# Fused norm, linear attention and 32-expert layer: larger output stores, SiLU read from PSUM, one more attention tile in the form by row

### What is the reference?

```python
xn = layernorm(x)
out = x + linear_attention(xn) + ffn(xn)         # the ffn returns xn + its experts' sum

# linear attention, causal, per head
q, k = (elu(q) + 1) * D**-0.5, elu(k) + 1
num[l] = q[l] @ sum_{m<=l} k[m] v[m]^T ;  den[l] = q[l] . sum_{m<=l} k[m]
att = (num / max(den, 1e-6)) @ W_out.T

# experts, t = rmsnorm(xn)
w, idx = softmax(top_k(t @ gate_w.T + gate_b, 4))
h1  = t @ w1[e].T + b1[e]
glu, lin = min(h1[..., ::2], 7), clip(h1[..., 1::2], -7, 7)
y_e = (glu * sigmoid(1.702 * glu) * (lin + 1)) @ w2[e].T
ffn = xn + sum_e w_e * (y_e + b2[e])
```

### Which lines change?

- The outputs of four pairs (eight 128-row tiles) go out in one DMA, from two buffers of four pairs each. A partition's piece is 8 rows of 512 bytes instead of 2, so that the rows of `expert_out` lie in another order, and the index `gidx` is worked out with shifts and masks.
- SiLU reads its input from PSUM, with no `min` before it; the bound is put on its result, `min(silu, SILU_MAX)`. The gate half and the linear half now lie in different PSUM banks with semaphores of their own; VectorE clips only the linear half, 256 columns instead of 512. The sizes of the bounds are unchanged.
- ScalarE reads 20 instead of 24 entries of the expert table for a body, and VectorE 12 instead of 16.
- `BY_ROW` goes from 2 to 3.
- The preparation and the store of the bias row are moved to a later place of the first stage.

```diff
-BY_ROW = 2
+BY_ROW = 3
+SILU_MAX = LIMIT * ALPHA / (1.0 + math.exp(-LIMIT * ALPHA))
...
-        gate_lin = pair("gate_lin", [P, 2, 2 * FT])
+        lin = pair("lin", [P, 2 * FT])
...
-        yo = pair("yo", [P, 2 * E], n=BUFS)
+        yos = [sb("yo", [P, 2 * BUFS * E])[:], goh[:, :, :].rearrange("p c n -> p (c n)")]
+        yo = [yos[q // BUFS][:, q % BUFS * 2 * E:(q % BUFS + 1) * 2 * E] for q in range(BODY)]
...
-            def store_rows(g, i, q):
-                sp.wait_ge(y_ready, ready(i * BODY + (g * NT + q)))
-                sp.dma_start(yd[g][ds(i * (BODY * 2 * FT) + q * 2 * FT, 2 * FT), :].rearrange("(p s) e -> p (s e)", p=P),
-                             yo[q % BUFS][:]).then_inc(y_stored[q % BUFS], 16)
+            def store_rows(g, i, b):
+                q = b * BUFS
+                sp.wait_ge(y_ready, ready(i * BODY + (g * NT + q + BUFS - 1)))
+                sp.dma_start(yd[g][ds(i * (BODY * 2 * FT) + q * 2 * FT, BUFS * 2 * FT), :].rearrange("(p s) e -> p (s e)", p=P),
+                             yos[b]).then_inc(y_stored[b], 16)
...
                     for q in range(BODY):
                         load_rows(g, i + 1, rows, q)
-                        store_rows(g, i, q)
+                        if q % BUFS == BUFS - 1:
+                            store_rows(g, i, q // BUFS)
...
             def swish(n, q):
-                act.wait_ge(up_ready, n + 1)
+                act.wait_ge(g_done, n + 1)
                 act.wait_ge(h_ready, since(n, 1))
-                act.activation(silu[q % 2][:], gate_lin[q % 2][:, 0, :], ACT.Silu, scale=ALPHA).then_inc(silu_ready, 1)
+                act.activation(silu[q % 2][:], GLB[q % 2][:, 0:2 * FT], ACT.Silu, scale=ALPHA).then_inc(silu_ready, 1)
...
-                at = experts(n, BODY + 2 * AHEAD)
+                out = experts(n, BODY)
+                second = seconds(n + 2 * AHEAD, BODY // 2 - (AHEAD // 2 if last else 0))
...
-                pe.wait_ge(up_ready, since(n, 1))
-                for h in range(2):
-                    for c in range(2):
-                        m = pe.matmul(GLB[q % 2][:, (2 * c + h) * FT:(2 * c + h + 1) * FT],
+                for c, (B, emptied, done) in enumerate(((GLB, silu_ready, g_done), (LNB, lin_ready, l_done))):
+                    pe.wait_ge(emptied, since(n, 1))
+                    for h in range(2):
+                        m = pe.matmul(B[q % 2][:, h * FT:(h + 1) * FT],
                                       wslot[q % BUFS][:, h * WROW + c * FF:h * WROW + (c + 1) * FF],
                                       xT[q % BUFS][:, h * FT:(h + 1) * FT], start=True, stop=True)
-                m.then_inc(up_done, 1)
+                    m.then_inc(done, 1)
...
-                TT(gate_lin[u][:, :, :], GLB[u].rearrange("p (c r) -> p c r", c=2),
-                   limit[:].unsqueeze(2).broadcast_to([P, 2, 2 * FT]), ALU.min).then_inc(up_ready, 1)
+                TS(lin[u][:], LNB[u][:, 0:2 * FT], 1.0 - LIMIT, 1.0 + LIMIT, ALU.max, ALU.min).then_inc(lin_ready, 1)
...
-                STT(hid[u][:], gate_lin[u][:, 1, :], 1.0 - LIMIT, silu[u][:], ALU.max, ALU.mult).then_inc(h_ready, 1)
+                STT(hid[u][:], silu[u][:], SILU_MAX, lin[u][:], ALU.min, ALU.mult).then_inc(h_ready, 1)
```

More of the change, by code:

```diff
@@ L12 @@
+import math
 from contextlib import ExitStack
@@ L107, in build @@
         b1s = sb("b1s", [NE, 2 * FF])
-        limit = sb("limit", [P, 2])
         T = SEQS * TPS
@@ L125, in build @@
         ek = pair("ek", [P, 2, TPS * TOPK])
-        oh = pair("oh", [P, TPS * TOPK, NE])
+        ohs = sb("oh", [P, SLOTS * TPS * TOPK, NE])
+        oh = [ohs[:, u * TPS * TOPK:(u + 1) * TPS * TOPK, :] for u in range(SLOTS)]
         goh = sb("goh", [P, SLOTS * TPS * TOPK, NE])
@@ L144, in build @@
         gsum = sb("gsum", [P, T * TOPK])
+        line, spot_in, tile_in = (goh[:, i * 8:(i + 1) * 8, :].rearrange("p c n -> p (c n)").bitcast(I32) for i in range(3))
         ones_e = sb("ones_e", [P, NE])
@@ L179, in build @@
         TB, GB, CTB, RB = bank, [kvb[:, 0, :], kvb[:, 1, :]], bank4, [ob[:, 0, :], ob[:, 1, :]]
-        XTB, GLB, YB = bank, [kvb[:, 0, :], kvb[:, 1, :]], [ob[:, 0, :], ob[:, 1, :]]
-        WB = [*GLB, *bank4]
+        XTB, GLB, LNB, YB = bank, [kvb[:, 0, :], kvb[:, 1, :]], bank4, [ob[:, 0, :], ob[:, 1, :]]
+        WB = [*GLB, *LNB]
         QB, CB, AB = bank[0], bank[1], bank4
@@ L204, in build @@
         xs_loaded = [sem(f"xs_loaded{q}") for q in range(BODY)]
-        ft_done, xT_ready, w_ready, w2nd_ready, up_done = sems("ft_done xT_ready w_ready w2nd_ready up_done")
-        up_ready, silu_ready = sems("up_ready silu_ready")
+        ft_done, xT_ready, w_ready, w2nd_ready, g_done, l_done = sems("ft_done xT_ready w_ready w2nd_ready g_done l_done")
+        lin_ready, silu_ready = sems("lin_ready silu_ready")
         h_ready, y_done, y_ready = sems("h_ready y_done y_ready")
-        y_stored = [sem(f"y_stored{q}") for q in range(BUFS)]
+        y_stored = [sem(f"y_stored{b}") for b in range(2)]
         xc_loaded = [sem(f"xc_loaded{u}") for u in range(2)]
@@ L293, in _ @@
                     sp.sem_inc(landed, 16)
-            for q in range(BUFS):
-                sp.sem_inc(y_stored[q], 16)
+            for b in range(2):
+                sp.sem_inc(y_stored[b], 16)
             part = SEQS // XLOADS
@@ L310, in _ @@
                 sp.dma_start(xs[g][NE * SEG:NE * SEG + FT, :], zeros[:]).then_inc(dummy_done, 16)
-            sp.wait_ge(bias_ready, 1)
-            sp.dma_start(b1_row, b1s[:]).then_inc(b1_kept, 16)
             def store_xc(s, u):
@@ L320, in _ @@
                     store_xc(i * 2 + u, u)
+            sp.wait_ge(bias_ready, 1)
+            sp.dma_start(b1_row, b1s[:]).then_inc(b1_kept, 16)
             sp.wait_ge(pads_ready, 1)
@@ L363, in _ @@
                         load_rows(g, i + 1, rows, q)
-                        store_rows(g, i, q)
+                        if q % BUFS == BUFS - 1:
+                            store_rows(g, i, q // BUFS)
                 if g < GROUPS - 1:
-                    for q in range(BODY):
-                        store_rows(g, BODIES - 1, q)
+                    for b in range(2):
+                        store_rows(g, BODIES - 1, b)
             def load_xn(s, u):
@@ L388, in _ @@
                 load_combine(s, s)
-            for q in range(BODY):
-                store_rows(GROUPS - 1, BODIES - 1, q)
+            for b in range(2):
+                store_rows(GROUPS - 1, BODIES - 1, b)
             load_xn(2, 0)
@@ L426, in _ @@
                 if pair_of % (GSEQ // 2) == 0:
-                    for q in range(BUFS):
-                        pool.wait_ge(y_stored[q], 16 * (NT // BUFS * (g + 1) + 1))
+                    for b in range(2):
+                        pool.wait_ge(y_stored[b], 16 * (BODIES * (g + 1) + 1))
                 for k in range(TOPK):
@@ L536, in rows_in @@
                 act.wait_ge(ft_done, n + 1)
-                act.wait_ge(up_done, since(n, BUFS - 1))
+                act.wait_ge(l_done, since(n, BUFS - 1))
                 act.activation(xT[q % BUFS][:], XTB[q % 2][:, 0:2 * FT], ACT.Copy).then_inc(xT_ready, 1)
             def swish(n, q):
-                act.wait_ge(up_ready, n + 1)
+                act.wait_ge(g_done, n + 1)
                 act.wait_ge(h_ready, since(n, 1))
-                act.activation(silu[q % 2][:], gate_lin[q % 2][:, 0, :], ACT.Silu, scale=ALPHA).then_inc(silu_ready, 1)
+                act.activation(silu[q % 2][:], GLB[q % 2][:, 0:2 * FT], ACT.Silu, scale=ALPHA).then_inc(silu_ready, 1)
             def rows_out(n, q, es, stored):
                 act.wait_ge(y_done, n + 1)
-                act.wait_ge(y_stored[q % BUFS], stored)
+                if stored is not None:
+                    act.wait_ge(y_stored[q // BUFS], stored)
                 for h in range(2):
-                    m = act.activation(yo[q % BUFS][:, h * E:(h + 1) * E], YB[q % 2][:, h * E:(h + 1) * E], ACT.Copy,
+                    m = act.activation(yo[q][:, h * E:(h + 1) * E], YB[q % 2][:, h * E:(h + 1) * E], ACT.Copy,
                                        scale=xin[q][:, ds(es[h] + (h * ROW + E), 1)])
@@ L554, in experts, with seconds, buffer_free @@
             def experts(n, count):
-                at = table(etab[0:1, ds(n * 2, 2 * count)], mybir.EngineType.Activation, NE - 1)
-                return {i - AHEAD: at[2 * i:2 * i + 2] for i in range(count)}
+                return table(etab[0:1, ds(n * 2, 2 * count)], mybir.EngineType.Activation, NE - 1)
+            def seconds(n, count):
+                return table(etab[0:1, ds(n * 2 + 3, 4 * count - 3, 4)], mybir.EngineType.Activation, NE - 1)
+            def buffer_free(g, i, q):
+                return i * 16 + 16 * (g * BODIES + 1) if q % BUFS == 0 else None
             def tiles(g, i, first=False, last=False):
                 n = i * BODY + g * NT
-                at = experts(n, BODY + 2 * AHEAD)
+                out = experts(n, BODY)
```

(61 more changed lines are left out.)

### What does the profiler show before the change?

One profiled execution on the slowest core, in us unless ns is written; L12 is line 12 of the kernel. 1 busy time (PEld: TensorE's weight loads), 2 busy tenths in 40 slices (PEclk: granted clock), 3 DMA queues, 4 the chain that ended last, 5 costly groups with the idle time before them and its releaser, 6 DMA issues.

```text
span 896.0 us, 19591 instructions
## 1 busy us (share of the span) xinstructions
PE 690.2 (77%) x4778; PEld 588.8 (66%) x4778; DVE 685.1 (76%) x1763; ACT 402.2 (45%) x1115; POOL 625.2 (70%) x516
## 2 busy tenths in 40 slices
PE   0324444700998988968888987999999999999996
PEld 0324343300887877867877876787878888887775
DVE  2789999970777777746777875788888888888885
ACT  0748788310776767746766767112112211111110
POOL 0067777777777777768888888888787887878200
PEclk9999999965999999979999999899999999999999
DMA  8512244522667677658878888233343333323200
GB/s 287 239 66 111 107 151 171 189 89 96 192 209 216 204 216 212 198 135 175 188 169 184 177 181 188 36 48 62 76 67 88 64 66 69 62 76 59 41 27 24
DMA packets 139031, 116.83 MB, mean 130 GB/s; under 512 B 18320, under 2 KB 127344, under 8 KB 138864
## 3 DMA queue, kind: packets, MB, share of 16 engines
q1 hardware_dynamic: 97008, 78.63, 29.7%
q0 software_dynamic: 41984, 37.78, 20.0%
HBM read 59.52 MB, written 56.82 MB: 130 GB/s over the span
## 4 chain that ended last, share of the span: by engine, by line
PE 41%; DVE 16%; issue 11%; SPq 9%; POOL 7%; DMA 6%; ACT 6%; DVEq 3%; ACTq 1%; POOLq 0%
PE bank L787 7%; POOL expert_rows L418 7%; PE ob L812 6%; PE kvb L715 5%; DMA xin<-expert_rows 5%; SPq L335 4%; PE bank L790 3%; DVE gate_lin L1146 3%; PE kvb L760 3%; PE bank L770 2%; SPq L244 2%; ACT xn L457 2%; PE ob L724 2%; PE bank L704 2%; PE ob L799 2%
## 5 line engine op out<-in xcount | busy, mean ns | idle before, releaser
L443 POOL DMA_INDIRECT xres<-expert_out,gidx x192 | 304.0, 1583 | 62.8 <-issue 58.2
L418 POOL DMA_INDIRECT expert_rows<-xr,sidx x256 | 252.8, 987 | 128.1 <-issue 80.5
L1146 DVE TENSOR_TENSOR gate_lin<-kvb,limit 128x512 f32<-128x512 f32 x160 | 110.7, 692 | 109.2 <-PE kvb L715 88.9
L715 PE MATMUL kvb<-xT,wslot 128*128 128x128 f32 x1280 | 175.3, 281 | 0.2
L715 PEld LDWEIGHTS kvb<-xT,wslot 128*128 128x128 f32 x1280 | 158.1, 194 | 4.3 <-issue 0.7
L724 PE MATMUL ob<-wslot,hid 128*128 128x128 f32 x640 | 107.5, 290 | 19.2 <-DVE hid L1155 17.0
L704 PE MATMUL bank<-cst,xin 128*128 128x128 f32 x320 | 66.3, 290 | 60.9 <-issue 40.0
L1216 DVE TENSOR_TENSOR xr<-bank,xr 128x512 f32<-128x512 f32 x128 | 87.3, 682 | 29.7 <-PE bank L787 29.2
L724 PEld LDWEIGHTS ob<-wslot,hid 128*128 128x128 f32 x640 | 83.7, 190 | 33.4 <-DVE hid L1155 32.3
L550 ACT ACTIVATE yo<-ob,xin 128x128 f32<-128x128 f32 x320 | 97.7, 356 | 3.1 <-PE ob L724 2.0
L544 ACT ACTIVATE silu<-gate_lin 128x256 f32<-128x256 f32 x160 | 66.6, 416 | 68.8 <-DVE gate_lin L1146 67.2
(11 more groups left out here) (160 smaller groups left out, 1181.9 us busy)
## 6 DMA issues: line engine op xcount, KB each, us to landing
xin<-expert_rows SPq DMA_DIRECT2D x320, 80.0 KB
expert_out<-yo SPq DMA_DIRECT2D x160, 128.0 KB
W<-weights SPq DMA_DIRECT2D x1, 6144.0 KB, 18.0
expert_rows<-zeros SPq DMA_DIRECT2D x66, 80.0 KB, 17.3
spill<-xc SPq DMA_DIRECT2D x16, 320.0 KB, 2.3
expert_rows<-xr,sidx POOLq DMA_INDIRECT x256, 2.3
xc<-spill SPq DMA_DIRECT2D x16, 256.0 KB, 3.2
out<-xr SPq DMA_DIRECT2D x16, 256.0 KB, 3.3
```

The source lines that it names most:

```text
L418: pool.indirect_dma_start(out=xs[g][:, :], out_offset=bass.IndirectOffsetOnAxis(ap=sidx[:, n:n + 1], axis=0), in_=row(s * TPS + t, 0, ROW) ...
L443: pool.indirect_dma_start(out=xres[:, (s * TPS + t) * E:(s * TPS + t + 1) * E], out_offset=None, in_=yd[g][:, :], in_offset=where, compute ...
L715: m = pe.matmul(GLB[q % 2][:, (2 * c + h) * FT:(2 * c + h + 1) * FT], wslot[q % BUFS][:, h * WROW + c * FF:h * WROW + (c + 1) * FF], xT[q ...
L1146: TT(gate_lin[u][:, :, :], GLB[u].rearrange("p (c r) -> p c r", c=2), limit[:].unsqueeze(2).broadcast_to([P, 2, 2 * FT]), ALU.min).then_in ...
```

### What were the times without the change?

| | |
|---|---|
| measured time, median of 3 | 900.7 us (900.69 to 902.53) |
| profiled execution, its time | 898.91 us |
| its span | 896.0 us |
| TensorE busy, matmuls | 690.2 us (77%) |
| VectorE busy | 685.1 us (76%) |
| ScalarE busy | 402.2 us (45%) |
| GpSimd busy | 625.2 us (70%) |
| granted TensorE clock, mean | 0.966 |

### What did the forecast say?

It took SyncE's queue to bound the expert stage and PE attention; 48 us and 13 us make 61 us, capped by GpSimd's gathers at 57, with 50 us forecast to reach the end: 850 us, range 834 to 872.

### Did it help?

Run time went up by 1.8%.

The changed kernel takes 918.3 us (median of 4, 914.6 to 920.4) against 900.9 us before (median of 4 in the same session): slower by 1.5 to 2.2%, the ratio is 1.0184 with a 95% interval of 1.0148 to 1.0221. The profiled execution has a span of 915.4 us, 19.4 us more than before.

The account below looks back on a forecast made before the run.

Parts of the forecast that it names:

- 48 us off the expert stage: Expert stage: a body of eight pairs falls from 16.7 to 14.2 us; twenty bodies save about 48 us.
- 13 us off attention: Attention: one more tile by row moves work from PE to DVE, 0.8 us for each of 16 sequences, 13 us.
- let 50 of them reach the end: Whole kernel: of 61 us saved, at most 57 reach the end, less larger stores and busier DMA; 50 us forecast.
- SyncE's queue for the limit of the expert stage: Expert stage: SyncE's queue issues without pause, 16.7 us a body; six of eight stores fewer leave it 13.1 us.
- TensorE's 14.5 us for a body: Expert stage: PE's own work is next after the queue, 14.5 us a body, an upper bound, as matmuls overlap.
- the body at 14.2 us: Expert stage: a body of eight pairs takes 14.2 us after the change, against 16.7 us before.
- The cap: GpSimd's gathers: 33 us of slack plus a start 24 us earlier let the end come forward by 57 us at most.
- The strongest way to a slower kernel: 512 KB stores hold ScalarE and delay row loads, 1 us a pair; DVE limits attention; 915 us, slower at 0.03.

### Why was the prediction wrong: two reads of a table?

The prediction was 850 us (834 to 872), faster with a chance of 0.96; the kernel took 918.3 us against 900.9. It counted 48 us off the expert stage, 13 us off attention, and let 50 of them reach the end. Two steps of it failed: it put ScalarE's table reads at nothing, and they cost about 41 us; and it took SyncE's queue for the limit of the expert stage, and with the reads mended that stage was 5.6 us shorter, not 48.

**The main cause, which the prediction left out.** At the head of each body of eight pairs ScalarE reads expert numbers from a table in SBUF into registers. The change turned one read of 24 entries into one of 16 and one of 13. The first takes 1.1 us, the second 2.9 us, and ScalarE, whose copies feed TensorE, stands still for 4.1 us, about 2.4 us more than with one read. With the one read of 24 put back alone, 1.64 us long, the changed kernel took 876.8 us in place of 918.3, and the expert stage fell from 362.5 to 320.0 us. With these two reads put alone into the kernel before, that kernel took 947.0 us in place of 903.6. TensorE's granted clock in the stage was 0.93 and 0.94 in the two kernels with the pair of reads and 0.98 in the two without: a part of the cost may have come by way of the clock, and it was not separated. The prediction gave the change in these reads no term, and the description of the change had "20 instead of 24 entries": the slice of the second read holds 13 entries, of which four are used. With four entries read the kernel took 883.6 us.

**Why the second read is long.** Reads in a row from a multiple of four entries took about 0.07 us an entry: 4 in 0.31, 16 in 1.1, 24 in 1.64 us. Reads from elsewhere, or with a step, took 0.22 to 0.25 us an entry: 13 in a row 3.0, 13 with a step 2.9, 14 in 3.3, 15 in 3.4, 4 with a step 1.0 us. Moved to a multiple of four entries, the second read fetched 16 in 1.06 us and the kernel took 887.7 us. So a read is slow without a step (13 in a row), without an odd first entry (15 from an even one) and without an odd number (14), and the place behind another read does not make it slow. A read from a multiple of four is the simplest rule that fits; an even number of entries from an even one that is no multiple of four was not tried, and could be quick too. That four neighbours come in one access of 16 bytes is an inference from these times. Whether a step of four from a multiple of four is slow was not tried. The Trainium skill, in "Runtime: NRT & Kernel Launch", section "Instruction fetch mechanics", gives about 200 ns a register for a TENSOR_LOAD, even in bulk; the 0.22 to 0.25 us here are near it, and the 0.07 us of a read in a row from a multiple of four is not.

**The pace of the expert stage.** The prediction held that SyncE's queue, issuing without pause, was the limit, and that TensorE's 14.5 us for a body came next, and put the body at 14.2 us. With the pair of reads replaced by one the stage still takes 320.0 us against 325.6 before, 16.0 us for each of 20 bodies. With that read mended and the store cut up again by pair, the stage took 319.9 us: six stores fewer bought nothing here. Nor was the queue without pause in the kernel before. Its list of waits, 225 to 546 us, shows SyncE waiting for ScalarE's outputs, ahead of loads and ahead of stores, for 23.7 us, 1.2 us a body:

```profile
SPq L335 <- ACT yo L550: 16.3, 20, 3.0
SPq L341 <- ACT yo L550: 7.4, 7, 1.5
```

And when only the two reads were put into that kernel, ScalarE's longer stop, 2.4 us, came through in each body, at 2.2 us by the measured times. Queue and engines form one ring, since a load waits for the output eight pairs back.

What set the pace is to be seen on VectorE in mid-body (start us, us). The kernel before:

```profile
446.24 0.42 DVE L1155 SCALAR_TENSOR_TENSOR hid<-gate_lin,silu 128x256 f32<-128x256 f32 x1
446.79 0.69 DVE L1146 TENSOR_TENSOR gate_lin<-kvb,limit 128x512 f32<-128x512 f32 x1
447.57 0.36 DVE L1137 COPY wslot<-W 128x384 f32 x1
447.85 0.42 DVE L1155 SCALAR_TENSOR_TENSOR hid<-gate_lin,silu 128x256 f32<-128x256 f32 x1
...
449.72 0.41 DVE L1155 SCALAR_TENSOR_TENSOR hid<-gate_lin,silu 128x256 f32<-128x256 f32 x1
```

The changed kernel with one read:

```profile
430.19 0.42 DVE L1171 SCALAR_TENSOR_TENSOR hid<-silu,lin 128x256 f32<-128x256 f32 x1
430.72 0.42 DVE L1163 TENSOR_SCALAR lin<-bank 128x256 f32<-128x256 f32 x1
431.52 0.36 DVE L1155 COPY wslot<-W 128x384 f32 x1 [0.38 <-PE ob L739]
431.80 0.42 DVE L1171 SCALAR_TENSOR_TENSOR hid<-silu,lin 128x256 f32<-128x256 f32 x1
...
433.67 0.42 DVE L1171 SCALAR_TENSOR_TENSOR hid<-silu,lin 128x256 f32<-128x256 f32 x1
```

The product for one pair (`hid`) releases the down matmuls, these free a weight slot, VectorE copies weights into it, and only then comes the product for the next pair. From product to product it is 1.61 us with one copy and 1.87 us with two, in both kernels. VectorE's smaller clip ends 0.27 us sooner and is followed by a wait of 0.38 us for the down matmuls: the time taken off the clip became a wait. Two pairs thus take 3.48 us and eight 13.9 us, as before the change. No run shortened this loop alone; that it sets the pace is read from the traces. The other 2.1 us of the 16.0 us are mainly two longer distances in each body. One is at the reads at its head, VectorE's own of 1.1 us among them: from 443.42 to 446.00 us it is 2.58 us from product to product. The other is at rows that land late, from 438.78 to 441.81 us, 3.03 us, where TensorE waits:

```profile
439.35 0.43 PE L719 MATMUL bank<-cst,xin 128*128 128x128 f32 x2 [0.99 <-DMA xin<-expert_rows]
```

SyncE's own table read stands behind the 512 KB store and took 1.9 us there, 1.1 us behind a store of 128 KB; as the stage was as long with either, this alone does not explain the late rows.

**Attention.** The prediction said 0.8 us for each sequence, 13 us in all, as the third tile takes 16 head-sum matmuls off TensorE and gives VectorE two reductions. The groups by line, 650 to 850 us, show the exchange; the times of one instruction are those of before:

```profile
L1239 DVE TENSOR_REDUCE xr<-xr 128x64 f32<-128x512 f32 x61 | 41.4, 678 | 0.0
...
L827 PE MATMUL ob<-cst,xr 128*128 128x16 f32 x160 | 19.4, 263 | 0.0
```

Stretches of one sequence each (length, PE, PEld, DVE, ACT, POOL, clock, DMA share, GB/s), in the kernel before:

```profile
710.79:730.81 20.02, 20.02 (x140) 16.63 (x139) 16.86 (x33) 3.81 (x7) 16.92 (x11) 1.00 0.40 63
772.77:793.38 20.61, 20.21 (x138) 16.54 (x138) 18.14 (x34) 3.80 (x8) 16.44 (x14) 1.00 0.35 69
```

And in the changed kernel:

```profile
718.58:737.88 19.30, 18.67 (x111) 13.92 (x112) 17.89 (x34) 3.92 (x8) 16.04 (x11) 1.00 0.40 65
797.96:818.88 20.92, 20.29 (x111) 15.64 (x111) 19.18 (x36) 3.92 (x8) 16.22 (x15) 0.92 0.28 72
818.88:838.79 19.91, 18.87 (x112) 13.84 (x112) 19.11 (x36) 3.92 (x8) 16.56 (x12) 1.00 0.35 63
```

At the full clock a sequence takes 19.3 us in place of 20.0, and 19.9 in place of 20.6 in the later part, where both kernels are slower: 0.7 us, nearly the forecast 0.8. With two tiles by row put back alone it took 20.1 us, so the gain is the third tile's. But four of the last sequences took 20.7 to 20.9 us, 1 us more, with a part of them at the lower level of the clock, 1.2 GHz. The chain of the changed kernel shows the same eight matmuls at either level:

```profile
742.36 0.99 PE bank L785 x8
...
802.48 1.89 PE bank L785 x8
```

So sixteen times 0.7 us, less four times 1 us, is 7 us by this estimate, and 6.7 us reached the end and not 13. What brought the clock down stays open. TensorE had gaps in these sequences, but the kernel before kept 1.00 with gaps too (20.21 of 20.61 us), and so did the changed kernel at 18.67 of 19.30 us.

**The gathers.** The prediction let GpSimd's gathers cap the gain. No wait of VectorE for a gather stands in the list of waits from 600 to 900 us of the changed kernel; its last gather is issued soon after 850 us, 60 us ahead of the end. The cap was never reached, and the step that set it went untested.

**A gain that was not counted.** The preparation of the bias row was moved behind the first sequences. In the kernel before the start hangs on its load, as the chain of that kernel shows:

```profile
12.08 5.95 DMA b1s<-b
```

Its first scatter of rows is at 47.7 us (one line's instructions, first and last start):

```profile
L418 POOL DMA_INDIRECT expert_rows<-xr,sidx x256: 957/963/2014, 47.7 to 380.3; - x128
```

That of the changed kernel is at 37.9 us:

```profile
L424 POOL DMA_INDIRECT expert_rows<-xr,sidx x256: 956/960/1892, 37.9 to 369.0; - x128
```

The scatters hold their pace, and the expert stage begins 10.8 us earlier. The diff showed the moved wait and the prediction passed over it. It wasn't undone alone, so its size is read from the two traces, and that the moved wait is the whole of it is argued, not shown.

The strongest way to a slower kernel that the prediction named, large stores that hold ScalarE at its buffers and VectorE as attention's limit, at 915 us, hit the time by chance: a stop of ScalarE it was, but by its table reads, as the 876.8 us with one read show.

### What carries over to other kernels?

Cost a read of registers at the head of a loop like an instruction of the engine that makes it: it stops that engine, and here 2.4 us in a body came through at 2.2 us in a kernel whose DMA queue was thought the limit. Count the entries of a slice in the built program, read from a multiple of four entries and in a row (the form that was quick here), and rather read a few too many (24 in 1.64 us) than pick them (13 in 2.9 us). Before a busy queue is taken for the bound, look at its own list of waits, and follow the ring it stands in to the other loops; here the way from product to product took 1.74 us a pair against the queue's 1.75, six stores fewer for a body bought nothing, and all that was changed in the stage bought 0.3 us a body.

### What did the runs show of the hardware that was not expected?

- A register read from SBUF took 0.07 us an entry in a row from a multiple of four entries (16 in 1.06 us), 0.22 to 0.25 us from elsewhere (13 in 2.9 us, 4 in 1.0 us); a read of a single entry took 0.28 us. The Trainium skill, in "DMA: Bandwidth & Descriptors", section "Latency and other measured facts", states a floor of about 600 ns for such a load; here 0.28 and 0.31 us were measured, and the measurement decides.
- SyncE's read of 16 entries took 1.7 to 2.2 us right behind a 512 KB store, and 1.0 to 1.3 us behind a store of 128 KB or with none before it.
- In attention the granted clock of the changed kernel was 0.93 from 800 to 850 us, with TensorE busy 48.3 of 50 us, and 1.00 from 700 to 750 us, with 48.7; in the kernel before it was 1.00 in both. In the expert stage it was 0.93 and 0.94 in the kernels with the pair of reads, 0.98 with one read.
